# Router product with the weights standing, bank jobs and VectorE steps at other units, in an attention and mixture-of-experts kernel

### What is the reference?

```python
# attention: x is (16, 512, 256), D = 16
xn = layernorm(x)
q, k, v = xn @ Wq.T + bq, xn @ Wk.T + bk, xn @ Wv.T + bv
scores = einsum('bhqd,bhkd->bhqk', q, k) * D ** -0.5
scores[:, :, 0, -1] = scores[:, :, -1, 0] = -1e9
x = x + einsum('bhqk,bhkd->bhqd', softmax(scores), v).reshape(B, N, E) @ Wo.T
# experts
y = layernorm(x)
s = (y @ router_w.T + router_b) / max(temperature, 0.1)
for _ in range(3):
    s = s - logsumexp(s, axis=-1)
    s = s - logsumexp(s, axis=-2)
gates = exp(s) / (sum(exp(s), -1) + 1e-8)
topk_gates, topk_idx = normalized top 2 of gates
out_e = (relu(y @ wg[e]) * (y @ wp[e])) @ wo[e]
x = x + sum over the two experts of out_e * gate
```

### Which lines change?

The router product had the turned activations as the standing operand (128x128 weights, 8 columns moving, eight matmuls in two pieces at units 10 and 11). Now the router's weights stand, padded with zeros to 32 columns, and the activations move, 128 columns at a time, in eight matmuls that write four groups of 32 partitions, in one piece at unit 10. VectorE turns the 128x128 result back in 32x32 blocks into a tile of its own (`logits`), and scales it into the routing scores two units later.

The pieces of the bank jobs are moved so that they miss the units that weigh values, except the router's. VectorE's normalization of values, its turning back, and the layer norm of the next batch go to other units, and for the first two routing groups the routing steps of VectorE keep out of the sixteen units listed in POOL_UNITS.

```diff
--- before.py
+++ after.py
@@ -30,22 +30,22 @@
 
 MISC = [
     ("max_rows", 3, "act", "prev", (3,)),
-    ("q_proj", 1, "act", "cur", (0, 1, 3, 4)),
-    ("xn_cols", 0, "act", "routed", (6,)),
-    ("xn_cols", 1, "act", "routed", (7,)),
-    ("router", 0, "dve", "routed", (10, 11)),
+    ("q_proj", 1, "act", "cur", (0, 1, 4, 5)),
+    ("xn_cols", 0, "act", "routed", (7,)),
+    ("xn_cols", 1, "act", "routed", (8,)),
+    ("router", 0, "dve", "routed", (10,)),
     ("k_proj", 1, "act", "cur", (12, 13, 15, 16)),
-    ("v_proj", 0, "dve", "cur", (22, 23, 24, 26)),
+    ("v_proj", 0, "dve", "cur", (21, 23, 24, 25)),
     ("max_rows", 0, "act", "cur", (25,)),
-    ("v_proj", 1, "dve", "cur", (30, 31, 32, 34)),
+    ("v_proj", 1, "dve", "cur", (29, 31, 32, 33)),
     ("x_cols", 0, "act", "next", (36,)),
-    ("x_cols", 1, "act", "next", (38,)),
+    ("x_cols", 1, "act", "next", (37,)),
     ("max_rows", 1, "act", "cur", (39,)),
-    ("q_proj", 0, "act", "next", (40, 41, 42, 43)),
-    ("k_proj", 0, "act", "next", (46, 47, 48, 49)),
+    ("q_proj", 0, "act", "next", (40, 41, 43, 44)),
+    ("k_proj", 0, "act", "next", (45, 47, 48, 49)),
     ("max_rows", 2, "act", "cur", (53,)),
-    ("att_out", 0, "dve", "prev", (54, 55, 56, 57)),
-    ("att_out", 1, "dve", "prev", (58, 59, 60, 61)),
+    ("att_out", 0, "dve", "prev", (52, 53, 55, 56)),
+    ("att_out", 1, "dve", "prev", (57, 59, 60, 61)),
 ]
 
 
@@ -111,6 +111,7 @@
 
 
 DVE_UNIT, DVE_ROUTE, DVE_LATE = 1.11, 0.35, 0.75
+POOL_UNITS = (1, 4, 5, 6, 7, 8, 9, 18, 19, 20, 45, 46, 47, 51, 52, 53)
 
 
 def dve_work():
@@ -125,11 +126,11 @@
         if present(b, "cur"):
             for s in range(UNITS_A_BATCH):
                 work[at + s] += 0.62
-        for who, some in (("prev", (3, 6, 10, 19, 22, 36, 39, 43)), ("cur", (51, 54))):
+        for who, some in (("prev", (3, 11, 13, 19, 22, 36, 39, 43)), ("cur", (51, 55))):
             for s in some:
                 if present(b, who):
                     work[at + s] += 0.62
-        for who, some in (("next", {5: 0.7, 7: 0.7, 9: 0.4, 18: 0.7, 21: 0.7}), ("prev", {59: 0.7, 63: 0.7}),
+        for who, some in (("next", {5: 0.7, 7: 0.7, 9: 0.4, 24: 0.7, 28: 0.7}), ("prev", {59: 0.7, 63: 0.7}),
                           ("routed", {0: 0.4, 2: 1.6})):
             for s, us in some.items():
                 if present(b, who):
@@ -164,7 +165,8 @@
                 if ROUTE_EVACS[name] == "dve":
                     work[u + 1] += DVE_ROUTE
             if eng == "dve":
-                while late(u) + max(0.0, work[u] + DVE_ROUTE - DVE_UNIT) > DVE_LATE:
+                while (late(u) + max(0.0, work[u] + DVE_ROUTE - DVE_UNIT) > DVE_LATE
+                       or n < EARLY_GROUP and u % UNITS_A_BATCH in POOL_UNITS):
                     u += 1
                 work[u] += DVE_ROUTE
             at[eng].setdefault(u, []).append((n, name, it))
@@ -304,7 +306,8 @@
         bias = sb("bias", [P, 2, 2], F32)
         bvb = sb("bvb", [P, E], F32)
         rw = sb("rw", [NE, E], F32)
-        rwT = sb("rwT", [P, KT, NE], F32)
+        rwT = sb("rwT", [P, KT, 32], F32)
+        logits = sb("logits", [P, TT, 32], F32)
         rbb = sb("rbb", [P, NE], F32)
         tmp1 = sb("tmp1", [P, 1], F32)
         tinv = sb("tinv", [P, 1], F32)
@@ -383,6 +386,8 @@
         edge_set = sem("edge_set")
         edges_placed = sem("edges_placed")
         ident_set = sem("ident_set")
+        rw_cleared = sem("rw_cleared")
+        logits_set = sem("logits_set")
         w_turned = sem("w_turned")
         w_copied = sem("w_copied")
         bias_scaled = sem("bias_scaled")
@@ -553,13 +558,13 @@
                     for t in range(TT):
                         last = nc.tensor.transpose(o[:, t * P:(t + 1) * P], xn[:, t, arg * P:(arg + 1) * P], ident[:, :])
                 elif name == "router":
-                    if piece == 0:
-                        for k in range(KT):
-                            wait_emptied(pe, ("xn_cols", k, b))
-                    for t in range(2 * piece, 2 * piece + 2):
-                        for k in range(KT):
-                            last = mm(o[:, t * NE:(t + 1) * NE], xnc[:, k, t * P:(t + 1) * P], rwT[:, k, :],
-                                      k == 0, k == KT - 1)
+                    for k in range(KT):
+                        wait_emptied(pe, ("xn_cols", k, b))
+                    for k in range(KT):
+                        blocks = xnc[:, k, :].rearrange("p (t j r) -> p j t r", t=TT, j=4)
+                        for j in range(4):
+                            last = mm(o[32 * j:32 * j + 32, 0:P].rearrange("p (t r) -> p t r", t=TT), rwT[:, k, :],
+                                      blocks[:, j, :, :], k == 0, k == KT - 1)
                 if piece == pieces - 1:
                     last.then_inc(job_full[bank], 1)
 
@@ -824,7 +829,8 @@
                 act.wait_ge(w_turned, 9 + n)
                 copy((wvT, woT)[n // 2][:, n % 2, :], src).then_inc(w_copied, 1)
             act.wait_ge(w_turned, 13)
-            copy(rwT[:, :, :], s1[:, 0, 0:KT * NE].rearrange("p (k n) -> p k n", k=KT)).then_inc(w_copied, 1)
+            act.wait_ge(rw_cleared, 1)
+            copy(rwT[:, :, 0:NE], s1[:, 0, 0:KT * NE].rearrange("p (k n) -> p k n", k=KT)).then_inc(w_copied, 1)
 
             act.wait_ge(q_split, 6)
             for c in range(PAIRS):
@@ -1023,13 +1029,18 @@
                                                    src.rearrange("p (t e) -> p t e", t=2),
                                                    xres[:, 2 * arg:2 * arg + 2, :], ALU.add)
                 elif name == "router":
-                    n = routed_in(b - 2)
-                    first, _, _, half = group_of(n)
-                    t0 = (b - 2 - first) * TT
-                    last = nc.vector.scalar_tensor_tensor(
-                        out=sc[:, half, t0:t0 + TT, :], in0=src[:, 0:TT * NE].rearrange("p (t n) -> p t n", t=TT),
-                        scalar=tinv[:, 0:1], in1=per_expert(rbt[:, :], TT), op0=ALU.mult, op1=ALU.add)
+                    wait(dve, logits_set, b - 2)
+                    last = nc.vector.transpose(logits[:, :, :].rearrange("p t n -> p (t n)"), src[:, 0:TT * 32])
                 last.then_inc(job_read[bank], 1)
+
+            def scale_logits(b):
+                n = routed_in(b - 2)
+                first, _, _, half = group_of(n)
+                t0 = (b - 2 - first) * TT
+                wait_emptied(dve, ("router", 0, b))
+                nc.vector.scalar_tensor_tensor(
+                    out=sc[:, half, t0:t0 + TT, :], in0=logits[:, :, 0:NE], scalar=tinv[:, 0:1],
+                    in1=per_expert(rbt[:, :], TT), op0=ALU.mult, op1=ALU.add).then_inc(logits_set, 1)
 
             links = [0]
 
@@ -1145,7 +1156,7 @@
                 elif name == "row_max":
                     if it == 0:
 
-                        wait_emptied(dve, ("router", 0, first + count - 1 + 2))
+                        dve.wait_ge(logits_set, first + count)
                     link(red(red1, s_, AX_X, ALU.max))
                 elif name == "less_row":
                     tt(s_, s_, along(red1, nt), ALU.subtract).then_inc(less_row_max, 1)
@@ -1301,7 +1312,7 @@
                     scale_out(i - 1, (i - 1) % METAS)
 
             to_empty = emptied_at("dve")
-            TURN_AT = (3, 3, 4, 3)
+            TURN_AT, NORM_AT, BACK_AT = (3, 3, 4, 3), (11, 6, 7, 7), (13, None, 11, None)
 
             def body(b):
                 for step in range(GROUPS):
@@ -1317,15 +1328,15 @@
                                 ln_statistics(0, xin, b + 1, ((0, 1) if s == 5 else (2, 3)))
                             if at == (0, 9):
                                 ln_means(0, b + 1)
-                            if at in ((1, 2), (1, 5)):
-                                ln_apply(0, xin, xin, b + 1, ((0, 1) if s == 2 else (2, 3)))
+                            if at in ((1, 8), (1, 12)):
+                                ln_apply(0, xin, xin, b + 1, ((0, 1) if s == 8 else (2, 3)))
                         if present(b, "cur" if step == 3 else "prev"):
                             vb, vg = b if step == 3 else b - 1, (step + 1) % GROUPS
                             if s == TURN_AT[step]:
                                 turn_values(vb, vg)
-                            if s == TURN_AT[step] + 3:
+                            if s == NORM_AT[step]:
                                 normalize_values(vb, vg)
-                            if s == TURN_AT[step] + 7 and vg % 2 == 1:
+                            if s == BACK_AT[step]:
                                 turn_back(vb, vg // 2)
                         if present(b, "prev"):
                             if at in ((3, 11), (3, 15)):
@@ -1343,6 +1354,8 @@
                                     dve.wait_ge(base_set, b - 2)
                                     wait_job(dve, ("xn_cols", 1, b - 1))
                                 ln_apply(1, xn, xres, b - 2, range(TT))
```

(3 more changed lines are left out.)

### What did one profiled run look like?

The page is one execution under the profiler, slowest core; times in us unless marked ns, Lnnn a source line. Parts: engine busy times, 40 slices in busy tenths (PEclk is TensorE's granted clock), DMA queues, the critical chain, the costliest instruction groups (busy, mean ns, idle before and its releaser), DMA issues.

```text
span 1989.1 us, 29782 instructions
## 1 busy us (share of the span) xinstructions
PE 1893.1 (95%) x9758; PEld 1176.6 (59%) x9759; DVE 1114.4 (56%) x2216; ACT 853.7 (43%) x1576; POOL 816.2 (41%) x962
## 2 busy tenths in 40 slices
PE   4899999999999999999999989999999999999996
PEld 2334444444444444444444338888888888888885
DVE  4688878887787887887888932223111111111111
ACT  2566666666566666566666651111111111111110
POOL 2123322322235532244532553444676444454442
PEclk8999999999899999999999999999999999999998
DMA  3312222222222221222221226555786565555552
GB/s 87 79 52 93 81 68 94 80 76 77 75 76 77 89 83 60 86 80 66 91 78 60 84 63 199 149 131 151 133 156 140 151 154 131 156 137 148 157 134 27
DMA packets 197483, 204.26 MB, mean 103 GB/s; under 512 B 49961, under 2 KB 156449, under 8 KB 197345
## 3 DMA queue, kind: packets, MB, share of 16 engines
q1 hardware_dynamic: 165184, 164.74, 26.1%
q0 software_dynamic: 31360, 37.38, 12.0%
q10 hardware_dynamic: 800, 0.39, 0.1%
HBM read 115.37 MB, written 35.82 MB: 76 GB/s over the span
## 4 chain that ended last, share of the span: by engine, by line
PE 79%; DVE 8%; ACT 3%; issue 3%; DMA 2%; POOL 2%; SPq 1%; ACTq 0%; DVEq 0%; POOLq 0%
PE s L654 25%; PE s L494 17%; PE misc L494 13%; PE pv L667 12%; PE pv L494 9%; DVE mx L1270 4%; PE s L644 2%; ACT prob L884 1%; DVE stats L994 1%; ACT qk L817 1%; DVE xn L1004 1%; PE misc L544 1%; DVE att L1253 1%; POOL rstd L1432 1%; ACT parts L817 1%
## 5 line engine op out<-in xcount | busy, mean ns | idle before, releaser
L1270 DVE TENSOR_REDUCE mx<-s 128x1 f32<-128x512 f32 x1024 | 678.1, 682 | 192.2 <-PE s L494 185.4
L884 ACT ACTIVATE prob<-s 128x512 f32<-128x512 f32 x1024 | 594.9, 598 | 422.8 <-PE s L494 420.9
L494 PE MATMUL s<-stacks 101*128 101x512 bf16 (+1 forms) x2048 | 598.1, 385 | 51.0 <-DVE mx L1270 22.0
L654 PE MATMUL s<-xin,wup 128*128 128x256 f32 x2272 | 507.0, 380 | 2.7 <-DMA wup<-in_L_ffn_wp 2.7
L654 PEld LDWEIGHTS s<-xin,wup 128*128 128x128 f32 x2272 | 431.9, 191 | 62.8 <-issue 4.2
L494 PEld LDWEIGHTS s<-stacks 101*128 101x128 bf16 (+1 forms) x2048 | 184.5, 99 | 323.7 <-DVE mx L1270 110.1
L1518 POOL DMA_INDIRECT out<-prob,meta x142 | 225.9, 1591 | 344.6 <-DVE prob L1285 261.2
L916 ACT ACTIVATE xc<-s 128x512 f32<-128x512 f32 x142 | 84.8, 597 | 530.1 <-PE s L654 530.1
L1278 DVE TENSOR_TENSOR qk<-xc,s 128x512 f32<-128x512 f32 x142 | 97.7, 688 | 370.4 <-PE s L654 370.4
L494 PE MATMUL pv<-prob,vau 128*32 128x512 f32 x2048 | 274.4, 608 | 11.9 <-ACT prob L884 9.3
L667 PE MATMUL pv<-wos,qk 128*128 x1136 | 258.5, 380 | 0.9 <-DVE qk L1278 0.9
(11 more groups left out here) (174 smaller groups left out, 1363.4 us busy)
## 6 DMA issues: line engine op xcount, KB each, us to landing
stacks<-parts SPq DMA_DIRECT2D x762, 64.0 KB
wup<-in_L_ffn_wg SPq DMA_DIRECT2D x71, 512.0 KB, 4.6
wup<-in_L_ffn_wp SPq DMA_DIRECT2D x71, 512.0 KB, 5.6
xin<-in_L_attn_x SPq DMA_DIRECT2D x16, 512.0 KB, 4.0
xres<-in_L_attn_x SPq DMA_DIRECT2D x16, 512.0 KB, 3.9
xn_scratch<-xn SPq DMA_DIRECT2D x16, 512.0 KB, 3.1
out<-xres SPq DMA_DIRECT2D x16, 512.0 KB, 4.1
wos<-in_L_ffn_wo SPq DMA_DIRECT2D x16, 256.0 KB, 2.7
```

The source lines that it names most:

```text
L494: return nc.tensor.matmul(o, l, r, start=start, stop=stop)
L654: last = nc.tensor.matmul(o[half][:, part * TILE:(part + 1) * TILE], wup[:, r % RING, which, k, (2 * half + part) * P:(2 * half + part + 1 ...
L884: nc.scalar.activation(prob[:, t % 2, u % GH, :], s2[:, u % 2, :], ACT.Exp).then_inc(exp_done, 1)
L1270: nc.vector.tensor_reduce(mx[:, g % 2, s % TT, s // TT:s // TT + 1], s1[:, s1_bank(g * STEP + s), :], AX_X, ALU.max)\
```

### What were the times without the change?

| | before |
|---|---|
| time, median of three executions | 1990.51 us (1988.39 to 1994.77) |
| the profiled execution: its own time, its span | 1990.84 us, 1989.1 us |
| TensorE matmul busy (PE) | 1893.1 us, 95% |
| TensorE weight loads (PEld) | 1176.6 us, 59% |
| VectorE busy (DVE) | 1114.4 us, 56% |
| ScalarE busy (ACT) | 853.7 us, 43% |
| GpSimd busy (POOL) | 816.2 us, 41% |
| chain that ended last | PE 79%, DVE 8%, ACT 3%, issue 3%, DMA 2%, POOL 2% |

### What was expected?

TensorE was taken to bound the attention stage. Savings of 20 us (router) plus 8 (waits, low clock) less 7 (new waits), about 21 us, gave 1970 us, between 1955 and 1987.

### What happened to the run time?

Faster: a run takes 3.3% less time than it did.

The changed kernel takes 1928.20 us (median of four, 1926.33 to 1929.13), the kernel before 1992.64 us beside it (1988.39 to 1999.37). The ratio is 0.967, 95% interval 0.964 to 0.970: faster by 64 us, about three times what was forecast. The profiled execution took 1929.13 us, its span is 1927.4 us.

The account below looks back on a forecast made before the run.

Parts of the forecast that it names:

- Step 1: Attention stage: TensorE sets the pace, busy 71.26 of 73 us; time returns only if it does less or waits less.
- Step 2: Router: 2.1 us a batch before, 0.55 plus 0.3 after; saves 1.2 a batch, about 20 us in 16 batches.
- Step 3: Attention stage: with the value normalization moved, 8 us of TensorE's row-maximum waits and low clock go.
- Step 4: Attention stage: part of the router's saving turns into waits for VectorE or ScalarE, costing 7 us.
- The mechanism behind VectorE's late steps: Attention stage: TensorE's longest row-maximum wait, 1.66 us, follows a value normalization that took 1.41 us; the change moves it.
- The way to the other side: Late row maximum or router evacuation: 2 us wait, 3 us half clock in 14 batches, about 2038 us; slower, chance 0.06.

### Why the forecast had the direction and a third of the size

**The main cause.** The change took 64.4 us off by the medians and 61.7 by the two traces, and fifteen batches of the attention stage, where TensorE sets the pace, are 63.7 us shorter. The largest part is the new table of bank jobs, which alone made the kernel 36.7 us faster (1958.9 against 1995.6 us) and without which the changed kernel is 21.2 us slower (1949.4 against 1928.2). The turned router alone gave 25.2 us (1970.5 against 1995.7), and 10.8 us are lost without it. VectorE's steps are worth 12.1 us in the changed kernel (1940.3 us with them put back), and about 21 us with the router but the old table (1970.5 and 1949.4); alone they were not tried. The parts overlap: put back one at a time the three cost 44 us together, while the router alone and the table alone already give 62 us. Two things are shared. Either of these two removed most or all of two spells of half clock, in batches that took 78.4 and 76.8 us where their neighbours took about 70. And at the start of the experts' stage a chain of loads takes back some of what is won.

**Step 1, TensorE is the limit in the batches: right.** It was busy for 71.3 of 73 us in the forecast's stretch, and every part that shortened its work or its waits shortened the batches. The stretch was called a batch and is a little more than one: a batch took 69 to 72 us there.

**Step 2, the router saves 1.2 us a batch, 20 us in all: the saving came out, by two errors that cancel.** The forecast took 2.1 us before, twice the length of a recorded row, and 0.85 after. From start to start a router product took 1.72 us before, 0.4 less than twice that row, whose end overlaps the next product, and 0.58 after, 0.27 less than forecast: 1.15 us saved at the full clock, 18 us over the fifteen batches and 20.6 over all sixteen router products, spells of half clock included. The estimate's model, four value products with 32 columns standing and 512 moving in 1.06 us, a quarter of the columns, twice, gives 0.55 us, near the measured 0.58; the 0.3 us added for weight loads were not needed. The Trainium skill, page "TensorEngine Tiling (Array Packing)", section "When to Use Tiling", names this case: swap the standing and the streaming operand and tile the columns where the streaming side is no more than 64 wide. The trace agrees with the direction, 1.72 us to 0.58.

**Step 3, 8 us of waits and low clock go: this is the step that failed, by what it left out.** It looked only at waits for the row maxima and gave no price at all to the moved jobs, which alone gave 36.7 us. For what it did look at it was low as well: VectorE's steps put back cost 12.1 us. Where the time was, in fifteen batches (a batch is 64 units, and a value product comes in every fourth unit):
- Waits for ScalarE fell from 1.02 to 0.32 us a batch, 10 us in all. They stood in the kernel before in each batch: in a quiet one 0.68 us ahead of a value product and 0.41 us ahead of the query projection. With only the second transpose of the next rows put back from unit 37 to unit 38 they return (6.1 and 6.1 us over the stage) and a quiet batch is 0.95 us longer, the fifteen 9.8 us. In unit 37 ScalarE empties the first transpose and exponentiates, 1.2 us by its rows, while TensorE had no job to fill the time.
- Projections and attention output fell from 14.66 to 13.85 us, 12 us in all, without one product less. A piece with 128x128 float32 weights takes 0.53 us right behind the value products and 0.43 us behind a score product, since its weight load starts with it there and 0.22 us ahead elsewhere. The old table had eight such places a batch, the new one none.
- Waits for VectorE fell from 1.07 to 0.39 us, 10 us in all. With VectorE's steps put back they are 1.00 again.
- The score products' own time, start to start, fell from 32.12 to 31.06 us, 16 us in all. The jobs table brings nearly all of it: 31.22 with the table alone, and 32.02 with the table alone put back, in a kernel that has no half clock in these batches. Half of it are short waits for ScalarE, under 0.15 us each in the record: in 65 places before and 31 after, a score product started 0.41 to 0.52 us after the one before instead of 0.22, which makes 16 and 8 us. They stand where no job lies between two score products. For the other half the trace names no releaser; a part of it is the share of the score products in the 17 us of half clock that went, which cost 8.5 us over all rows.

**Step 4, 7 us of the router's gain turn into waits for VectorE or ScalarE: hardly.** With the router alone turned and all else as before, these waits went from 1.02 and 1.07 us a batch to 1.05 and 1.10, 1 us in all. In the changed kernel the router is worth less: put back, it adds 1.13 us of its own products and 0.88 us to a quiet batch. What grew were waits for DMA, and those stand elsewhere: one of 8.2 us near 93 us, 5.4 us before, and at the start of the experts' stage 8.7 us instead of 2.7.

**The mechanism behind VectorE's late steps: right.** The value normalization took up to 1.41 us before and never more than 0.43 after. With its old unit restored it takes 1.26 us when it starts 0.19 us after a GpSimd subtraction of 1.17 us, and ends 0.28 us behind it; TensorE then waits 1.10 us for the next row maximum. The Trainium skill, page "SBUF — State Buffer", section "Who interferes with whom", says that a VectorE instruction with two SBUF inputs contends with a GpSimd instruction that reads SBUF, and that the ports they share are an exclusive lock. The trace agrees in the main: the step ends only behind the other's end, but by 0.28 us and not by the 0.43 us that it takes alone, so part of it seems to have run before.

**The way to the other side, a wait of 2 us and half clock in every batch, 2038 us: it did not happen.** The longest wait for a row maximum after the change is 1.1 us, and there is no half clock from 98 us to 1098 us.

### What carries over to other kernels?

Where TensorE is 97% busy, its order of work still has time in it: list each product by what stands right before it and compare the same product's start-to-start time in the different places, since a weight load that cannot run ahead is counted as busy (0.53 against 0.43 us here, some 12 us over the kernel). A change that moves work between slots is to be priced slot by slot, with the waits for every engine that empties a bank, not only the engine on top of the list of waits. Judge a part by the time of the stage that it acts on as well as by the total: one entry of a table was worth 9.8 us in the batches and 4.0 us by the medians at the end, which is not clear of the noise, because the hand-over to the next stage was bound by a chain of loads. And look below the threshold of a list of waits: stalls of under 0.15 us, 65 of them, cost 16 us here and stood in no list.

### What did the hardware show beyond expectation?

- A weight load of 128 float32 columns right behind four products with 32 columns each did not run ahead: the load path was idle for 0.84 us, load and product began together, and the piece took 0.53 us to the next start instead of 0.43.
- The same stall was not followed by the same spell. The kernel before had two waits of 1.66 us for a row maximum, followed by 10.2 us of half clock (from 523 us) and by 6.8 us (from 816 us). With only the router turned both waits are there, 1.66 us each in the same batches: the first is followed by none (granted clock 1.00 from 518 to 530 us), the second by 3.4 us (from 801 us). With only the table of jobs moved, TensorE waited 12.2 us in all for row maxima, 1.1 us at most, and no such spell came from 96 to 1147 us.
- The hand-over was slow twice over: after 8.7 us of waits the first sixteen records of products with expert weights took 6.63 us at a granted clock of 0.55, against 3.65 us at 1.00 where TensorE came without a wait.
